# Linear attention, experts and mixer: squares summed per head with the heads' matrix stationary

## The diff under test

The sums of squares of one group take the matrix `head_sum` (now 32 columns wide, of which 8 are non-zero) as the stationary operand, and 512 tokens of squares move past it. The two halves of the channels are written to two strips of 32 PSUM partitions, for keys in partitions 0 to 63 and for queries in 64 to 127. ScalarE copies each to `sums`; four transposes turn `sums` back to tokens on partitions, and ScalarE copies the two parts of that into `diag`. The key stream stays eight steps long: both query projections now are step 2, values are steps 3 and 4, the sums 5 and 6, and the transposes step 7. The normalisation of the next group moves one step earlier with them.

```diff
-    c.head_sum = c.sbuf("head_sum", [P, H // KH])
+    c.head_sum = c.sbuf("head_sum", [P, 32])
...
+        sums = sb("square_sums", [P, 512])
...
-            elif name == "key" and part in (2, 3):
-                emptied += [(q_ready, 2 * i + part - 1)]
-            elif name == "key" and part in (4, 5):
-                emptied += [(v_ready, 2 * i + part - 3)]
+            elif (name, part) == ("key", 2):
+                emptied += [(q_ready, 2 * i + 1), (q_ready, 2 * i + 2)]
+            elif name == "key" and part in (3, 4):
+                emptied += [(v_ready, 2 * i + part - 2)]
+            elif name == "key" and part in (5, 6):
+                emptied += [(sums_kept, 2 * i + part - 4)]
             elif name == "key":
-                emptied += [(diag_ready, 2 * i + part - 5)]
+                emptied += [(diag_ready, i + 1)]
...
# TensorE
-                        for n, (w, half) in enumerate({1: ((wk, 0), (wk, 1)), 2: ((wq, 0),), 3: ((wq, 1),)}[part]):
+                        for n, (w, half) in enumerate({1: ((wk, 0), (wk, 1)), 2: ((wq, 0), (wq, 1))}[part]):
...
+                    elif part in (5, 6):
+                        bank = ps[work(step)]
+                        pe.wait_ge(squares, 2 * i + part - 4)
+                        pe.wait_ge(*work_emptied(step))
+                        for k in range(KH):
+                            at = 64 * (part - 5) + 32 * k
+                            m = pe.matmul(bank[at:at + 32, :], c.head_sum[:, :], sq[:, k, :], start=True, stop=True, skip_group_check=True)
+                        m.then_inc(diag_mm, 1)
                     else:
                         bank = ps[work(step)]
-                        pe.wait_ge(squares, 2 * i + part - 5)
+                        pe.wait_ge(sums_kept, 2 * i + 2)
                         pe.wait_ge(*work_emptied(step))
                         for t in range(G):
-                            for k in range(KH):
-                                at = t * H + k * (H // KH)
-                                m = pe.matmul(bank[:, at:at + H // KH], sq[:, k, t * P:t * P + P], c.head_sum[:, :],
-                                              start=(t == 0 and k == 0), stop=True, skip_group_check=True)
-                        m.then_inc(diag_mm, 1)
+                            m = pe.transpose(bank[:, t * P:t * P + P], sums[:, t * P:t * P + P], c.ident[:, :])
+                        m.then_inc(diag_turned, 1)
...
# ScalarE
-                    elif part in (6, 7):
-                        at = i % BG * G
-                        if b:
-                            act.wait_ge(sums_act, 5 * b - 2)
-                        act.wait_ge(diag_mm, 2 * i + part - 5)
-                        act.activation(diag[:, 7 - part, at:at + G, :].rearrange("p t h -> p (t h)"),
-                                       ps[work(step)][:, 0:G * H], ACT.Copy).then_inc(diag_ready, 1)
+                    elif part in (5, 6):
+                        at = 64 * (part - 5)
+                        if i:
+                            act.wait_ge(diag_turned, i)
+                        act.wait_ge(diag_mm, 2 * i + part - 4)
+                        act.activation(sums[at:at + 64, :], ps[work(step)][at:at + 64, :], ACT.Copy).then_inc(sums_kept, 1)
+                    elif part == 7:
+                        at = i % BG * G
+                        if b:
+                            act.wait_ge(sums_act, 5 * b - 2)
+                        act.wait_ge(diag_turned, i + 1)
+                        for n in range(2):
+                            m = act.activation(diag[:, 1 - n, at:at + G, :].rearrange("p t (k h) -> p t k h", k=KH),
+                                               view(ps[work(step)][:, :], [P, G], [32, KH], [1, H // KH], at=64 * n), ACT.Copy)
+                        m.then_inc(diag_ready, 1)
```

More of the change, by code:

```diff
@@ L120, in constants @@
     pool.affine_select(out=c.head_sum[:, :], in_=c.head_sum[:, :], compare_op=ALU.is_ge, fill=0.0,
-                       base=0, pattern=[[-DH, H // KH]], channel_multiplier=1).then_inc(c.made, 1)
+                       base=0, pattern=[[-DH, 32]], channel_multiplier=1).then_inc(c.made, 1)
     pool.wait_ge(c.made, 2)
     pool.affine_select(out=c.head_sum[:, :], in_=c.head_sum[:, :], compare_op=ALU.is_ge, fill=0.0,
-                       base=DH - 1, pattern=[[DH, H // KH]], channel_multiplier=-1).then_inc(c.made, 1)
+                       base=DH - 1, pattern=[[DH, 32]], channel_multiplier=-1).then_inc(c.made, 1)
 MADE = 3
@@ L306, in attention @@
         topped, x1_scaled = sem("logits_topped"), sem("x1_scaled")
+        sums_kept, diag_turned = sem("square_sums_kept"), sem("diag_turned")
         ld_cond, ld_wmod, mod_step = sems("ld_cond", 2), sems("ld_wmod", 4), sems("mod_step", 2)
@@ L556, in pool_program @@
             for name, part, i in order:
-                if name == "norm" or (name, part) == ("key", 4) and i + 1 < NG:
+                if name == "norm" or (name, part) == ("key", 3) and i + 1 < NG:
                     g = i if name == "norm" else i + 1
@@ L564, in pool_program @@
                     setup_over(pool)
-                if (name, part) == ("key", 4):
+                if (name, part) == ("key", 3):
                     pool.wait_ge(k_ready, 2 * i + 2)
@@ L569, in pool_program @@
                     pool.tensor_tensor(sq[:, :, :], kT[:, i % 2], kT[:, i % 2], ALU.mult).then_inc(squares, 1)
-                elif (name, part) == ("key", 6):
+                elif (name, part) == ("key", 5):
                     src = qT[:, :, i % BG * 512:i % BG * 512 + 512]
@@ L641, in pe_program @@
                 name, part, i = step
-                if step == ("key", 4, 0):
+                if step == ("key", 3, 0):
                     pe_late_setup()
@@ L664, in pe_program @@
                             m.then_inc(x_turned, 1)
-                    elif part in (1, 2, 3):
+                    elif part in (1, 2):
                         if part == 1:
                             pe.wait_ge(hT_ready, 2 * i + 2)
-                        for n, (w, half) in enumerate({1: ((wk, 0), (wk, 1)), 2: ((wq, 0),), 3: ((wq, 1),)}[part]):
+                        for n, (w, half) in enumerate({1: ((wk, 0), (wk, 1)), 2: ((wq, 0), (wq, 1))}[part]):
                             bank = ps[work(step, n)]
@@ L673, in pe_program @@
                             m.then_inc(proj_mm, 1)
-                    elif part in (4, 5):
+                    elif part in (3, 4):
                         bank = ps[work(step)]
@@ L677, in pe_program @@
                         for t in range(2):
-                            at = (2 * (part - 4) + t) * P
+                            at = (2 * (part - 3) + t) * P
                             for k in range(KH):
@@ L819, in act_program @@
                                            scale=1.0).then_inc(k_ready, 1)
-                    elif part in (2, 3):
-                        m_, at = part - 2, i % BG * 512
+                    elif part == 2:
+                        at = i % BG * 512
                         if i >= BG:
                             act.wait_ge(qdash, 8 * (i - BG + 1))
-                        act.wait_ge(proj_mm, 4 * i + 3 + m_)
-                        act.activation(qT[:, m_, at:at + 512], ps[work(step)][:, :], ACT.Identity, bias=bcol[:, 0, m_:m_ + 1],
-                                       scale=1.0).then_inc(q_ready, 1)
-                    elif part in (6, 7):
+                        for m_ in range(KH):
+                            act.wait_ge(proj_mm, 4 * i + 3 + m_)
+                            act.activation(qT[:, m_, at:at + 512], ps[work(step, m_)][:, :], ACT.Identity, bias=bcol[:, 0, m_:m_ + 1],
+                                           scale=1.0).then_inc(q_ready, 1)
+                    elif part in (5, 6):
[5 more added lines that the diff above has]
+                    elif part == 7:
                         at = i % BG * G
@@ L845, in act_program @@
                         act.wait_ge(es_added, TB * i)
-                    act.wait_ge(diag_ready, 2 * BG * (i + 1))
+                    act.wait_ge(diag_ready, BG * (i + 1))
                     act.activation(f_q[:, :, :], diag[:, 0, :, :], ACT.Exp, scale=-1.0).then_inc(sums_act, 1)
@@ L919, in dve_program @@
                 s = i % 2
-                if step == ("key", 4, 0):
+                if step == ("key", 3, 0):
                     dve_late_setup()
                     dve.wait_ge(ld_bv, 16)
-                elif step == ("key", 4, 2):
+                elif step == ("key", 3, 2):
                     dve_second_modulation()
@@ L934, in dve_program @@
                         copy_weight(n)
-                elif name == "key" and part in (4, 5):
-                    if part == 4 and i + 1 < NG:
+                elif name == "key" and part in (3, 4):
+                    if part == 3 and i + 1 < NG:
                         norm_statistics(i + 1)
-                    vt = i % BG * G + 2 * (part - 4)
```

(7 more changed lines are left out.)

## The computation

```
q = split_heads(query @ Wq.T + bq)
k = split_heads(query @ Wk.T + bk)
v = split_heads(query @ Wv.T + bv)
# _favorp(data, proj, is_query), d = 16
data_dash = einsum('bhnd,hjd->bhnj', d ** (-0.25) * data, proj)
diag = sum(data * data, axis=-1, keepdims=True) * (0.5 * d ** (-0.5))
stab = max(data_dash, axis=-1)            # keys: over tokens too
features = ratio * exp(data_dash - diag - stab) + EPS_FEAT
```

## The kernel as it stood

| what | value |
|---|---|
| time of the profiled execution | 2195.05 us |
| its span | 2193.2 us |
| mean granted clock of TensorE | 0.869 |
| TensorE matmuls busy | 1771.8 us, 81% |
| TensorE weight loads busy | 1342.6 us, 61% |
| VectorE busy | 1444.1 us, 66% |
| ScalarE busy | 783.1 us, 36% |
| GpSimd busy | 824.2 us, 38% |
| first and last start of the sums of squares (line 690) | 42.2 and 809.1 us |

### Its profile

How to read it: one execution, slowest core, us unless ns; L and a number is a source line. 1 busy time by engine, 2 the same in 40 slices (tenths; PEclk the granted TensorE clock), 3 DMA queues, 4 the chain that set the end, 5 groups by cost and what they waited for, 6 DMA issues and landing times. The chain is left out here.

```text
span 2193.2 us, 30966 instructions
## 1 busy us (share of the span) xinstructions
PE 1771.8 (81%) x11261; PEld 1342.6 (61%) x11261; DVE 1444.1 (66%) x3389; ACT 783.1 (36%) x1469; POOL 824.2 (38%) x840
## 2 busy tenths in 40 slices
PE   7878997899889978962538889888899910797998
PEld 4457775677567756741226767676778800685776
DVE  4556887588758866736987686868641138556774
ACT  2222443244324522423504334343334314114553
POOL 1211444143324432545321343434344458102554
PEclk7879998899889988965568999999999965897999
DMA  4010111111110101115212555555567660451111
GB/s 138 19 39 2 39 53 40 39 39 46 38 48 30 43 21 42 41 52 158 29 25 72 137 140 139 139 139 138 139 163 183 166 169 27 137 157 41 49 49 58
DMA packets 237635, 176.66 MB, mean 81 GB/s; under 512 B 81213, under 2 KB 231717, under 8 KB 237357
## 3 DMA queue, kind: packets, MB, share of 16 engines
q1 hardware_dynamic: 209228, 145.13, 22.6%
q0 software_dynamic: 18432, 27.54, 5.8%
q10 hardware_dynamic: 9824, 2.02, 0.5%
HBM read 133.39 MB, written 41.26 MB: 80 GB/s over the span
## 5 line engine op out<-in xcount | busy, mean ns | idle before, releaser
L1418 PE MATMUL ps<-late,w 128*128 128x256 f32 x1536 | 363.2, 391 | 0.0
L1418 PEld LDWEIGHTS ps<-late,w 128*128 128x128 f32 x1536 | 293.3, 196 | 38.3 <-issue 0.4
L1298 POOL DMA_INDIRECT acc<-late,token_index x96 | 161.3, 1680 | 345.9 <-DVE late L1752 318.2
L1588 ACT ACTIVATE late<-ps,b_columns 128x256 f32<-128x256 f32 x384 | 161.1, 470 | 183.0 <-PE ps L1418 183.0
L579 POOL TENSOR_TENSOR numerators<-numerators,eps_kv_sum 128x272 f32<-128x272 f32 x64 | 48.8, 762 | 422.9 <-DVE numerators L1011 422.4
L1752 DVE TENSOR_SCALAR late<-ps,gathered,inverse_sums 128x256 f32<-128x256 f32 x96 | 47.6, 537 | 157.7 <-PE ps L1442 153.1
L949 DVE TENSOR_REDUCE key_max<-ps 128x8 f32<-128x512 f32 x128 | 82.3, 683 | 92.2 <-PE ps L700 92.2
L766 PEld LDWEIGHTS ps<-kv_blocks,query_featuresT 128*128 128x128 f32 x1024 | 123.2, 197 | 1.2 <-issue 1.0
L766 PE MATMUL ps<-kv_blocks,query_featuresT 128*128 128x34 f32 x1024 | 123.6, 277 | 0.0
L2024 PE MATMUL ps<-h_by_channel,into 128*16 128x64 f32 x512 | 26.3, 226 | 112.0 <-DVE ps L2073 112.0
L1289 POOL DMA_INDIRECT gathered<-hrow,token_index x96 | 98.4, 1025 | 42.9 <-issue 29.0
(11 more groups left out here) (329 smaller groups left out, 4296.5 us busy)
## 6 DMA issues: line engine op xcount, KB each, us to landing
w<-in_L_ffn_W_dram SPq DMA_DIRECT2D x48, 1024.0 KB, 6.2
toeplitz_reversed<-kernel_dram SPq DMA_DIRECT2D x32, 512.0 KB, 3.8
w<-in_L_ffn_W_dram SPq DMA_DIRECT2D x48, 256.0 KB, 7.3
x_tiles<-in_L_attn_query_dram SPq DMA_DIRECT2D x16, 512.0 KB, 3.9
x_again<-in_L_attn_query_dram SPq DMA_DIRECT2D x16, 512.0 KB, 3.9
acc<-x_again SPq DMA_DIRECT2D x16, 512.0 KB, 3.0
hrow<-expert_in SPq DMA_DIRECT2D x16, 512.0 KB, 2.9
x_all<-acc SPq DMA_DIRECT2D x16, 512.0 KB, 8.5
```

The costliest lines, as they stand in the source:

```text
L1298: pool.indirect_dma_start(out=acc, out_offset=bass.IndirectOffsetOnAxis(idx[:, e // EG % 2, e % EG, t:t + 1], 0), in_=y[:, e % 3, t, :], i ...
L1418: m = pe.matmul(ps[HID[n % 3]][:, j % 2 * CAP:(j % 2 + 1) * CAP], w1[:, e % NW, j // 2 * KH + k, j % 2 * P:j % 2 * P + P], xgT[:, e % 2, k ...
L1588: m = act.activation(hT[:, e % 2, i, :], ps[HID[(4 * e + n) % 3]][:, i % 2 * CAP:(i % 2 + 1) * CAP], ACT.Gelu, bias=b1T[:, e * SK + i:e * ...
```

## On the chip

Slower: a run takes 1.4% more time than it did.

The changed kernel took 2223.78 us (median of four runs, 2222.1 to 2227.09) against 2197.77 us for the kernel before, timed beside it: a ratio of 1.0143 (95% interval 1.0105 to 1.0182). That is 1.4% slower, and outside the predicted range of 2182 to 2213 us.

The account below looks back on a forecast made before the run. TensorE was taken to set the pace in the first 860 us. About 5 us saved on the sums, less about 2 us of waits, the merged query projections unpriced, gave about 3 us less net: 2198 us, range 2182 to 2213.

Parts of the forecast that it names:

- The step that failed: Key stream: both query projections in one step remove one stretch of other work ahead of the sums; no time given.
- Waits were priced at their length: TensorE waiting while ScalarE's copies empty the two shared banks: about 2 us, mostly in the first batch.
- the strips overlap: New sums on TensorE: two products in separate 32-column strips partly overlap, a step taking three units instead of four, 1.41 us.
- what that saves: TensorE's sums and transposes: 3.44 us a group instead of 3.77, saving 0.33 us, about 5 us over 16 groups.
- About right: ScalarE: ScalarE's copies for the sums: 0.59 and 0.22 us each, 1.18 us a group, 19 us in all, off the bound.
- The rival that was named: TensorE's strips do not overlap, losing about 10 us, banks held longer add 4 or more: 2215 us; slower side 0.23.

## Review

### Why the prediction was wrong

**The main cause.** The kernel became 1.43% slower because the change moved the sums of squares, and with them the normalisation, by one step in a stream whose neighbours alternate between a long and a short stretch of work. The 1.9 us square of the queries on GpSimd had been hidden behind the long stretch of TensorE; it now had the short one. TensorE's wait for it rose from 2.1 to 35.0 us. With the key stream of the changed kernel merely started one slot later in three of the four batches, this wait vanished in those three (8.7 us are left, all in the batch that was not moved) and the kernel took 2200.66 us, ratio 1.0041 to the kernel before instead of 1.0143.

**The step that failed: the moved steps were priced at nothing.** The prediction said that both query projections in one step remove one stretch of other work ahead of the sums, and put no time to it. It counted the stretches between the steps and did not ask which stretch it was, the long or the short one, for TensorE, GpSimd and VectorE each. With the old sums put at the new places the kernel took 2266.17 us, 3.2% more than before, so with the old sums the places cost more than twice the loss that was measured; with the new sums at the old places it took 2190.44 us, ratio 0.9971. The places are the loss and the form is a gain.

**How the places cost time, in two engines.** GpSimd works its list in order, and its square stood behind the additions of the long stretch. With another buffer for it, and so no wait on the key sums, most of the loss stayed (2220.07 us); with the square one step earlier in GpSimd's list as well, TensorE's wait for it shrank to 3.8 us, yet the kernel still took 2215.49 us, since VectorE's 2.2 us of normalising now stood ahead of the subtraction that empties two banks (28.9 us of waits). With the normalisation back in its old place as well, it took 2195.91 us, ratio 1.0009. With these two placements (and the second buffer) the loss against the kernel before is gone within the measurement's interval (0.9986 to 1.0031); the gain that the new sums made at the old places, 0.9971, is not reached. The order of the steps, and how long each stretch between them is, can be read from the list of steps and the trace of the kernel before.

**Waits were priced at their length.** The prediction allowed 2 us for TensorE's waits and nothing for what runs behind them. After 3.28 us of idle the granted clock was 0.50 for the next 3.8 us, and four instructions that take 1.05 us took 1.92. The changed kernel and the one with the new sums at the old places run the same matmuls; between the steps that close the keys of the first and of the last batch they differ by 47.8 us, of which 12.1 are idle time and 35.7 the same products at a mean clock of 0.90 against 0.95. With the key stream one slot later the same stretch had only 5.7 us less idle time than in the changed kernel, now in shorter waits, but 21.7 us less busy time, at 0.93. The Trainium skill ("TensorE: Matmul & The Clock Gate", section "HAM oscillation — how this bites in real kernels") describes a kernel in which waits between bursts of matmuls bring the half clock back each time. For this wait the trace agrees: 0.50 behind it, 1.00 again 7 us later. How much of the 35.7 us each wait caused was not measured by itself.

**Right that the strips overlap, wrong by how much.** A step of the new sums is two products into separate strips of 32 partitions, two instructions each. The prediction took it to last three units of time of a full-width 512-column instruction (0.47 us), 1.41 us. The mean of 8.1/24 x 4 = 1.35 us at a clock of 0.95 seems to bear this out, but that is luck: it mixes steps of 1.05 us at the full clock with steps of 1.92 us at half clock. At the full clock the next product starts 0.98 us after the step did (263.94 and 264.92 us), so the four instructions take about two units, and the two products run beside each other almost wholly. The prediction's own evidence said so: products of half the height took 0.134 us where the full-width rate gives 0.235, which is 0.57 and not three quarters, and 4 x 0.57 x 0.47 us is 1.07 us. The Trainium skill ("TensorEngine Tiling (Array Packing)", section "Key Properties") says that different tiles can execute weight loads and matmuls in parallel. The trace agrees, with 0.98 us for four instructions where four of full width take 1.9.

**Mis-sized: what that saves.** It was put at 0.33 us a group, 5 us in all. With 0.98 us a step a group of new sums takes 2 x 0.98 + 0.63 = 2.6 us at the full clock where the old ones took 3.77, an estimate of 19 us over 16 groups. Over the whole of attention the sums fell from 74.4 us of busy TensorE to 44.8 and 11.1 for the transposes, 18.5 us less, and to 38.6 and 12.1, 24 us less, at the old places, where the clock was higher. The larger saving did not reach the end either: at the old places 24 us less TensorE gave 0.3% (about 6 us). The wait on ScalarE's copies of the turned query features went up from 7.6 to 19.0 us there. The rest of the difference was not followed up.

**About right: ScalarE.** Its copies take 0.59 and 0.22 us as foreseen and add 18.8 us to its busy time, where 19 were foreseen; TensorE waited 0.6 us for them.

**The rival that was named was the wrong one.** The way to the slow side was said to be strips that do not overlap, 2215 us. The time did end on that side, by another road.

**Still open.** The kernel with the old sums at the new places lost 3.2% against the same sums at the old places, the new sums only 1.7% (1.0143 against 0.9971). About 16 us of the larger loss lie in the first batch, where the step that closes its keys came at 171.4 us instead of 155.7. From there to the same step of the last batch the same instructions had 17.6 us more idle time and 43.9 us more busy time, at a mean clock of 0.86 against 0.91; for the new sums these were 12.1 and 35.7 us. So with both forms the slower products cost more than the idle time. Why the old form suffers more was not tried.

### What to carry to other kernels

When work moves in an interleaved order, write down for each engine what stands between the producer and the consumer before and after; the number of stretches says nothing if they alternate between long and short, and a shift by one place can be tested with one number. Look at every engine that walks the same list: here a square on GpSimd and a normalisation on VectorE moved along, and undoing the first only brought the wait for the second forward. And price a wait of TensorE above its length, since the products behind it may run at half the clock.

### What the runs showed of the hardware

In the changed kernel all six waits of 3.26 to 3.28 us for the query squares had the four instructions behind them at 1.92 us, half clock, and three waits of 1.66 to 1.67 us at the same place of other groups had them at 1.05.

A shorter wait can be followed by the lower clock, and need not be. With the query squares early, TensorE waited 0.36 us and then, behind the query sums, 1.29 us; the clock in the stretch behind was 0.55:

```profile
762.00:766.20 4.20, 2.57 (x14) 1.22 (x13) 4.20 (x6) 0.59 (x1) 4.20 (x5) 1.00 0.32 112
766.20:770.00 3.80, 3.78 (x16) 3.22 (x16) 3.73 (x9) 3.13 (x4) 1.91 (x3) 0.55 0.24 86
```

After a wait of 1.31 us at the same place of another group the clock stayed at 1.00:

```profile
215.75:219.00 3.25, 2.83 (x16) 1.84 (x16) 3.18 (x8) 2.61 (x4) 0.00 (x0) 1.00 0.00 0
```

Two fp32 products of 512 columns into neighbouring strips of 32 partitions, four instructions, took 1.05 us at the full clock from the first start to the last end, 0.98 us until the next product started, where a full-width instruction of 512 columns took 0.47 us (15.0/32): the two ran beside each other almost wholly.
